# One ODE kernel on eight cores: drive sums moved to GpSimd, bank fills laid earlier, and coupling loads and copies re-ordered

## The diff under test

- `drive`'s running sums inside a cell are made by GpSimd (`bridge`, one copy and six additions of 128x128), where TensorE made them in 14 matmuls on a held operand; TensorE then lays them into a bank with one matmul a block.
- The banks' base of `drive` is laid in round 0 and not after the rounds; the base of the reference stays there. Both of p's fills are laid in round 3, where the second came between the bases.
- The reference path is that of round 1 instead of 2. Its coupling sums are split over rounds 1 and 2, and ScalarE takes them from the bank after the rounds.
- The coupling's load is asked for after GpSimd has asked for two of its four gathers.
- The fp16 copies of the coupling leave the rounds: two chunks ahead of them, one inside round 0, and the fourth by GpSimd behind the sweep's matrices.
- The first march, the blends of `drive` and the scans are interleaved on VectorE; the row index takes two instructions less.
- In the sweep, stage 3 has one addition less (folded into the constant of `cubic`), and the two additions that begin `y` stand behind the last cell steps.

The diff, without the hunks that only declare tensors and semaphores:

```diff
@@ -26,7 +26,7 @@
 K = T // L
 KB = K // NB
 ROUNDS_ON_PATH = 4
-REFERENCE = 2
+REFERENCE = 1
 MARCH = 2
 SPAN = T // MARCH
 PER_SPAN = K // MARCH
@@ -49,6 +49,7 @@
 
 POINT_SHARE = [scaled(r) for r in REACH[:3]]
 OWN_LIFT = scaled(1.0 + REACH[0])
+OWN_LAST = scaled(MEAN_SHARE + REACH[3])
 LAST = scaled((MEAN_SHARE * (OWN_LIFT - REACH[0] + 2.0 * BEGIN * POINT_SHARE[1] + 0.5 * BEGIN * POINT_SHARE[2]) - 1.0) / BEGIN)
 
 SHIFT = ALPHA / BETA
@@ -93,7 +94,8 @@
 P_REST = sum(a - b for a, b in zip(P_ON_Q, P_HALF))
 
 
-WARM_UP, WARM_CHANGE = 24, 8
+WARM_UP = 24
+ASKED_FIRST = 1
 
 
 SWEEP_BOUND = 8e-2
@@ -153,7 +155,7 @@
         p_rest_eye = sb("p_rest_eye", [P, P], FP16)
         ones = sb("ones", [P, P])
         drive, plain_drive = (sb(n, [P, NC, T]) for n in ("drive", "plain_drive"))
-        drive_half = sb("drive_half", [P, NC, T], FP16)
+        drive_half, bridge = (sb(n, [P, NC, T], FP16) for n in ("drive_half", "bridge"))
         own_sum = sb("own_sum", [P, NC, MARCH])
         push = sb("push", [P, NC, MARCH])
         at = sb("at", [P, NC, MARCH + 1])
@@ -317,6 +320,7 @@
             for b, cs in sets:
                 sp.dma_start(x_t[:, cs], x[:, cs]).then_inc(x_loaded[b], 16)
             sp.dma_start(eye[:], identity).then_inc(eye_loaded, 16)
+            sp.wait_ge(gather_asked, 1)
             for b, cs in sets:
                 sp.dma_start(coup[:, cs], coupling[:, cs]).then_inc(coup_loaded[b], 16)
 
@@ -388,8 +392,8 @@
                     a.activation(by_half(less_sum), halves(of_drive), ACT.Copy, scale=-L * DT).then_inc(less_sum_ready, 1)
                 if r == REFERENCE:
                     a.activation(tanh_ref[:], pair[:, :, 1:], ACT.Tanh, scale=0.5).then_inc(tanh_ref_ready, 1)
-                    act.wait_ge(ref_summed, 1)
-                    a.activation(sums_ref[:], of_ref, ACT.Copy).then_inc(ref_ready, 1)
+            act.wait_ge(ref_summed, 1)
+            a.activation(sums_ref[:], of_ref, ACT.Copy).then_inc(ref_ready, 1)
 
             def take_p(h):
                 act.wait_ge(p_fill_ready, h + 1)
@@ -485,14 +489,6 @@
                     m = t.matmul(of_lean[:, c], lean_eye[j][:], drive_half[:, c, eighths(j)], start=c == j == 0, stop=c == NC - 1 and j == L - 1)
                 m.then_inc(cells_driven, 1)
 
-            def bridge(h, runs):
-                to = in_cells(filled[h], 0)
-                rows = in_cells(drive_half, h)
-                if runs[0] == 0:
-                    t.matmul(filled[h], nought[:], drive_half[:, :, steps(h)], start=True, stop=False)
-                for i in runs:
-                    t.matmul(to[:, :, :, i + 1:], step_eye[:], held(rows[:, :, :, i:i + 1], NC, KB, L - 1 - i), start=False, stop=False)
-
             def shares(to, steps_of, last):
                 cells = to.rearrange("p c (k j) -> p (c k) j", j=L)
                 rise = steps_of.rearrange("p c k -> p (c k)").unsqueeze(2).unsqueeze(3)
@@ -517,9 +513,17 @@
                         m = t.matmul(level[:, :, j:j + 1], bump_eye[j - 1][:], rise, start=False, stop=True)
                 m.then_inc(p_fill_ready, 1)
 
-            def base(h):
+            def base_of_drive(h):
                 t.matmul(sums[h], eye[:], drive[:, :, steps(h)], start=True, stop=False)
+
+            def base_of_reference(h):
                 t.matmul(in_cells(sums[h], 0), eye[:], held(sums_ref[:, :, h * KB:(h + 1) * KB].unsqueeze(3), NC, KB, L), start=False, stop=False)
+
+            def reference_sums(chunks):
+                for c in chunks:
+                    for j in range(NC):
+                        m = t.matmul(of_ref[:, c], coup[:, j, P * c:P * (c + 1)], tanh_ref[:, j], start=c == j == 0, stop=c == j == NC - 1)
+                return m
 
             pe.wait_ge(eye_loaded, 16)
             pe.wait_ge(lean_eyes_ready, 1)
@@ -542,36 +546,36 @@
                 t.matmul(into, p_eye[:], p_sum[:, :, 1:], start=False, stop=True).then_inc(sums_w_ready, 1)
                 if r == 0:
                     drive_of_cells(NC - 1)
+                    for h in range(NB):
+                        base_of_drive(h)
+                elif r == 1:
                     pe.wait_ge(fill_eyes_ready, 1)
-                    bridge(0, range(L - 1))
-                elif r == 1:
+                    pe.wait_ge(bridged, L - 1)
                     pe.wait_ge(less_sum_ready, 1)
-                    shares(filled[0], less_sum[:, 0], False)
-                    bridge(1, range(2))
-                elif r == 2:
-                    bridge(1, range(2, L - 1))
-                    shares(filled[1], less_sum[:, 1], False)
+                    for h in range(NB):
+                        t.matmul(filled[h], step_eye[:], bridge[:, :, steps(h)], start=True, stop=False)
+                        shares(filled[h], less_sum[:, h], False)
                     pe.wait_ge(tanh_ref_ready, 1)
                     for b in range(SETS):
                         pe.wait_ge(coup_loaded[b], 16)
                     pe.wait_ge(twice_lean_ready, 1)
-                    for c in range(NC):
-                        for j in range(NC):
-                            m = t.matmul(of_ref[:, c], coup[:, j, P * c:P * (c + 1)], tanh_ref[:, j], start=c == j == 0, stop=c == j == NC - 1)
-                    m.then_inc(ref_summed, 1)
+                    reference_sums(range(1))
+                elif r == 2:
+                    reference_sums(range(1, NC)).then_inc(ref_summed, 1)
                 else:
                     pe.wait_ge(p_low_ready, 1)
                     pe.wait_ge(p_part_ready, 1)
                     pe.wait_ge(p_bump_ready, 1)
-                    pe.wait_ge(sweep_eyes_ready, 1)
+                    pe.wait_ge(bump_eyes_ready, 1)
                     fill_p(0)
+                    pe.wait_ge(ref_ready, 1)
+                    fill_p(1)
             pe.wait_ge(q_part_ready, 1)
             for h in range(NB):
                 shares(filled[h], q_part[:, h], True).then_inc(fill_ready, 1)
-            pe.wait_ge(ref_ready, 1)
-            base(0)
-            fill_p(1)
-            base(1)
+            for h in range(NB):
+                base_of_reference(h)
+            pe.wait_ge(sweep_eyes_ready, 1)
 
             pe.wait_ge(consts_set, 2)
             with pe.While(keep_on(pe)):
@@ -594,7 +598,7 @@
                                 pe.wait_ge(point_half_ready[h], i)
                                 t.matmul(into, p_of_q[k - 1][i][:], point_half[i - 1][:, h], start=False, stop=False, skip_group_check=True)
                         if k == 0 and h == 0:
-                            pe.wait_ge(half_ready, NC * SETS)
+                            pe.wait_ge(half_ready, NC)
                         pe.wait_ge(shift_ready[h], k + 1)
                         for c in range(NC):
                             for j in range(NC):
@@ -615,7 +619,8 @@
 
                 for h in range(NB):
                     pe.wait_ge(q_end_ready[h], 1)
-                    base(h)
+                    base_of_drive(h)
+                    base_of_reference(h)
 
                 pe.wait_ge(p_miss_ready, NB)
                 for j in range(CELL):
@@ -674,7 +679,8 @@
             for j in range(PER_SPAN):
                 m = g.memset(ramp[:, j:j + 1], (2 * j + 1) / PER_SPAN)
             m.then_inc(ramped, 1)
-            g.memset(nought[:], 0.0)
+            in_cell = bridge[:].rearrange("p c (k j) -> p c k j", j=L)
+            g.memset(in_cell[:, :, :, 0], 0.0)
             g.memset(again[:], 1)
             g.memset(left[:], float(SWEEPS))
 
@@ -682,6 +688,8 @@
             for c in range(NC):
                 g.indirect_dma_start(out=near_rows[:, c], out_offset=None, in_=table,
                                      in_offset=bass.IndirectOffsetOnAxis(ap=row[:, c:c + 1], axis=0)).then_inc(gathered[c], 16)
+                if c == ASKED_FIRST:
+                    pool.sem_inc(gather_asked, 1)
 
             def scaled_eye(to, scale):
                 return g.tensor_scalar(to[:], eye[:], float(scale), None, ALU.mult)
@@ -696,17 +704,26 @@
                     g.memset(array[:, :, 0:1], 0.0)
             for j in range(1, L // 2 + 1):
                 scaled_eye(bump_eye[j - 1], -j * (L - j) / L / L)
-            scaled_eye(eye_half, 1.0)
+            scaled_eye(eye_half, 1.0).then_inc(bump_eyes_ready, 1)
+
+            pool.wait_ge(drive_half_ready, NC)
+            g.tensor_copy(in_cell[:, :, :, 1], drive_half[:, :, eighths(0)]).then_inc(bridged, 1)
+            for j in range(2, L):
+                pool.wait_ge(bridged, j - 1)
+                g.tensor_tensor(in_cell[:, :, :, j], in_cell[:, :, :, j - 1], drive_half[:, :, eighths(j - 1)], ALU.add).then_inc(bridged, 1)
+
             scaled_eye(minus_eye, -1.0)
-            scaled_eye(p_kept_eye, P_KEPT)
             for k in range(1, STAGES):
                 scaled_eye(begin_eye[k - 1], BEGIN if k == 1 else -0.5 * BEGIN if k == 2 else -1.5 * BEGIN)
```

(117 more changed lines are left out.)

## The program it belongs to

```python
def reference(x, cond, coupling, bias):          # x: (8, 256, 512)
    # first layer: each of the 512 columns of cond picks two neighbouring columns of x and blends them
    ix = (cond + 1.0) * 0.5 * (512 - 1)
    x0 = floor(ix); w1 = ix - x0; w0 = 1.0 - w1  # indices are clipped to 0..511
    x = x + w0[:, None, :] * x[..., x0] + w1[:, None, :] * x[..., x0 + 1]
    # second layer: 256 Runge-Kutta steps (DT = 0.01) of q and p, driven by x; trace of q is added
    def _derivative(q, p, drive, coupling, bias):
        dq = q - q ** 3 / 3.0 - p + drive + tanh(q) @ coupling.T + bias
        dp = EPSILON * (q + ALPHA - BETA * p)
        return (dq, dp)
    ...                                          # RK4, then clip of q and p to +-20
    return x + q_trace
```

## Where the time went without the edit

| what | us |
|---|---|
| median of 3 runs | 86.64 (86.64 to 87.84) |
| the profiled execution, its own time | 86.86 |
| its span, slowest core (core 7) | 85.1 |
| spans of the eight cores | 81.3 to 85.1 |
| PE busy on core 7 | 63.6 (75%) |
| DVE (VectorE) busy | 56.9 (67%) |
| ACT (ScalarE) busy | 35.5 (42%) |
| POOL (GpSimd) busy | 26.1 (31%) |

### Profiler output for the unedited kernel

One profiled execution on the slowest core, in us unless ns is written; L12 is line 12 of the kernel. 1 busy time (PEld: TensorE's weight loads), 2 busy tenths in 40 slices (PEclk: granted clock), 3 DMA queues, 4 the chain that ended last, 5 costly groups with the idle time before them and its releaser, 6 DMA issues. The chain is left out here.

```text
span 85.1 us, 1533 instructions; the slowest of 8 cores (81.3 to 85.1 us)
## 1 busy us (share of the span) xinstructions
PE 63.6 (75%) x522; PEld 42.6 (50%) x522; DVE 56.9 (67%) x151; ACT 35.5 (42%) x89; POOL 26.1 (31%) x81
## 2 busy tenths in 40 slices
PE   4999000899937987999989999997871999552930
PEld 4998000895626973654637466553441347330410
DVE  0707869806999918260068855999999999887350
ACT  6008949601606024050593996998700000920000
POOL 7378989989899940000000000000000000000000
PEclk9999965555999995559999999999999579985555
DMA  0489981000000000000000000000000000000033
GB/s 2 9 218 387 270 310 73 0 8 4 0 0 0 8 0 0 0 0 0 0 4 0 0 8 0 0 0 0 0 0 0 0 8 0 4 0 0 0 123 123
DMA packets 1480, 3.31 MB, mean 39 GB/s; under 512 B 320, under 2 KB 448, under 8 KB 1472
## 3 DMA queue, kind: packets, MB, share of 16 engines
q1 hardware_dynamic: 1152, 2.17, 8.9%
q0 software_dynamic: 320, 1.05, 3.8%
HBM read 2.69 MB, written 0.52 MB: 38 GB/s over the span
## 5 line engine op out<-in xcount | busy, mean ns | idle before, releaser
L601 PEld LDWEIGHTS bank<-shift,coup_half 128*128 128x128 f16 x128 | 7.4, 98 | 4.8 <-DVE shift L867 2.5
L601 PE MATMUL bank<-shift,coup_half 128*128 128x128 f16 x128 | 8.5, 219 | 1.0 <-DVE shift L867 0.4
L475 PE MATMUL bank<-ones 128*128 128x128 f32 x48 | 7.2, 322 | 1.2 <-POOL ones L670 1.2
L483 PE MATMUL bank<-drive_half,eighth_eye 128*128 128x32 f16 x32 | 2.6, 239 | 6.9 <-ACT drive_half L362 6.9
L475 PEld LDWEIGHTS bank<-ones 128*128 128x128 f32 x48 | 7.0, 236 | 1.2 <-POOL ones L670 1.2
L521 PE MATMUL bank<-drive,eye 128*128 128x512 f32 x8 | 5.8, 812 | 2.4 <-DVE q_end L724 2.4
L454 ACT ACTIVATE norm_tmp<-change 128x1024 f32<-128x1024 f32 x1 | 1.1, 1057 | 11.2 <-DVE change L927 11.2
L483 PEld LDWEIGHTS bank<-drive_half,eighth_eye 128*128 128x128 f16 x32 | 2.2, 127 | 7.0 <-issue 7.0
L522 PE MATMUL bank<-sums_ref,eye 128*128 128x512 f32 x8 | 5.0, 709 | 0.0
L422 ACT ACTIVATE tanh_q<-point 128x512 f32<-128x512 f32 x6 | 3.7, 622 | 2.4 <-DVE point L898 1.3
L683 POOL DMA_INDIRECT near_rows<-table,row x4 | 4.0, 1000 | 2.4 <-DVE row L736 1.6
(11 more groups left out here) (217 smaller groups left out, 167.5 us busy)
## 6 DMA issues: line engine op xcount, KB each, us to landing
coup<-coupling SPq DMA_DIRECT2D x2, 512.0 KB, 9.5
x_t<-x SPq DMA_DIRECT2D x2, 256.0 KB
out<-y SPq DMA_DIRECT2D x2, 256.0 KB, 2.0
eye<-identity SPq DMA_DIRECT2D x1, 64.0 KB
near_rows<-table,row POOLq DMA_INDIRECT x4, 7.6
small_t<-small SPq DMA_DIRECT2D x1, 4.0 KB, 1.7
```

Of the source, the lines that this page charges most:

```text
L475: t.matmul(unread, ones[:], ones[:], start=True, stop=True)
L483: t.matmul(of_drive[:, c], eighth_eye[:], drive_half[:, c, eighths(j)], start=c == j == 0, stop=c == NC - 1 and j == L - 1)
L601: m = t.matmul(into[:, c], coup_half[:, j, P * c:P * (c + 1)], shift[:, h, j], start=False, stop=c == j == NC - 1, skip_group_check=k > 0)
```

## Expected

GpSimd's list was to become the gate of the sweep; coupling sums 2.0 us sooner, stage 3's 0.9 and the tail's 0.3 made 3.2 us, less 0.7: 86.64 - 2.5 = 84.1 us, 8 times in 10 between 81.6 and 86.6.

## Timing with the edit

Slower: a run takes 3.8% more time than it did.

| | before | after |
|---|---|---|
| median, us | 86.64 (86.58 to 87.84, 4 runs) | 90.32 (89.58 to 90.67, 4 runs) |
| ratio after / before, 95% interval | | 1.038 (1.027 to 1.049) |
| profiled execution: span of the slowest core | 85.1 (core 7) | 88.8 (core 2) |
| spans of the eight cores | 81.3 to 85.1 | 85.7 to 88.8 |
| PE / DVE / ACT / POOL busy, slowest core | 63.6 / 56.9 / 35.5 / 26.1 | 64.0 / 54.3 / 35.6 / 33.0 |

A forecast was written before the change was run, and what follows sets the result against it.

The forecast's parts named there:

- The gate: Entrance of the sweep's loop: GpSimd's last constant comes at about 40.2 us, and the loop opens only then.
- half drive complete, GpSimd may start: Ahead of GpSimd's list: it waits for the half drive, expected at 16.95 us or a little later, taken as 17.
- copy and six additions: Drive's inner sums on GpSimd: seven small operations of some 0.6 us, 4.2 us together.
- rest of the list, the coupling copy included: GpSimd's list from minus_eye to its last memset, 17.05 us, plus a 128x512 copy of about 2 us.
- last memset to first tanh: At the sweep's entrance: last constant at 40.2 us, first tanh at 40.6.
- the strongest way to the other side: Before the sweep: TensorE waits 4 us, clock falls to 1.2 GHz, two stages grow 4 us; about 88 us.
- charged 0.7 us: Deduction for TensorE idling before the sweep and starting at the lower clock, and coupling landing later before ScalarE's work.
- its main case: Whole kernel: loop opens at 40.2 us, coupling sums 2.0 us sooner, time 84.1 us; faster by over 2% 0.60.
- The rounds: Ahead of the sweep: expected to end 1 to 2 us sooner, despite 3 us of base matmuls in round 0.
- ready for the sweep: TensorE before the sweep: expected to be ready at 38 to 41 us.
- 0.9 us from stage 3: In the sweep: stage 3 loses two additions of 0.61 us on busy VectorE; about 0.9 us should arrive.
- 0.3 from the tail: End of the sweep: moved y of 1.28 us gives 0.3 us, since TensorE answers nearly as late.

## Review

### Why the prediction was wrong

**The main cause.** The changed kernel took 90.3 us because GpSimd, which was made to wait for the half drive (`drive_half`, ScalarE's fp16 copy of `drive`) and then to make drive's inner sums, reached the end of its list at 43.7 us in place of 30.7, and the last memset of that list opens the sweep's loop for ScalarE and TensorE. ScalarE idled 5.1 us and TensorE 3.8 us at that entrance, and TensorE then ran the sweep's first matmuls at 1.2 GHz. With nothing moved but that memset and the two ahead of it, to where GpSimd stood idle, the kernel took 84.3 us, 3.2% under the kernel before; with the inner sums put back on TensorE it took 85.5 us.

**The gate was named, and placed 3.5 us too early.** The forecast had GpSimd's last memset as what opens the loop, at 40.2 us, the sum of the first three terms below; it was 43.7. The terms, each against what the trace shows:

| term | forecast, us | measured, us |
|---|---|---|
| half drive complete, GpSimd may start | 17 | 19.7 |
| copy and six additions | 4.2 | 6.0 |
| rest of the list, the coupling copy included | 19 | 18.0 |
| last memset to first tanh | 0.4 | 1.4 |

The first two are the step that failed, by 2.7 and 1.8 us; the third gave back 1.0.

The half drive was taken to be complete when it was before, at 16.95 us or a little later; it was at 19.62. Of these 2.7 us, 1.5 lie in the blends of `drive` on VectorE, the last of which ended at 18.04 in place of 16.49: the first gather's data was used at 13.55 in place of 12.19. The other 1.1 us are ScalarE's order. It makes the half drive behind the first pair's tanh, square and two exponentials, and that pair, which VectorE's march yields, now stood behind blends, so its tanh went from 13.53 to 17.16 us and the half drive was complete 1.58 us after the last blend, in place of 0.46. With the march put back ahead of the blends alone it was 0.46 again, on all eight cores within 0.01 us, GpSimd's last memset came at 41.9 us and the kernel took 89.1 us, 1.3 less, though the intervals of the two ratios overlap (1.012 to 1.033 and 1.027 to 1.049).

Why the gathers came later is open. In the three traces with the coupling's load where it was, the latest core used its first gather at 12.7 to 12.8 us; in the five with the load behind two gathers, at 13.2 to 13.95. But the cores of any one run lie 1.2 to 3.1 us apart, and no run changed that order alone.

The additions were costed at some 0.6 us each, the price of scaled identities with one input; with two inputs, one of them strided, they took 0.78 to 1.0. The Trainium skill says in GPSIMD Engine Reference, section Engine selection, that elementwise work with two inputs is about twice as slow on GpSimd as on VectorE. The trace agrees in kind, with a wider gap at this small size: VectorE adds a 128x128 tile (float32) in 0.29 us where GpSimd took 0.78 (float16).

The last term was read too low, from ScalarE's 0.38 us ahead of the first tanh in the kernel before. There the gate had long been open, and what it showed was the loop's entry hidden behind other work. With the gate last, the first tanh starts 1.5 us after the start of the last memset: 43.62 to 45.12, and 41.93 to 43.44, 43.28 to 44.78, 41.67 to 43.17 in three more kernels, and 1.50 or 1.51 us on each core of the changed one.

**The clock was named as the strongest way to the other side, and charged 0.7 us; it cost 2.46.** The first coupling sums took 1.91 us in place of 1.05, at a granted clock of 0.50 from 46 to 50 us, after TensorE had stood idle for 3.8 us. With 14 matmuls of ones in that wait the clock stayed at 1.00 and the kernel took 88.1 us, 2.3 less. The Trainium skill describes this in TensorE: Matmul & The Clock Gate, Part 1: the lower clock is the default, and activity releases it. The traces agree, on the side of the fall as well. The forecast named this as its strongest way to a slower kernel (TensorE waits 4 us, the first two stages grow by 4 us, about 88 us) and set it beside its main case as something separate. They were one event: a later gate is also a longer idle time, and both were paid, the first tanh 2.5 us later than before and the first stage 2.5 us longer. In the main case itself, with the loop open at 40.2 us and TensorE ready at 38 to 41, a small charge was not unreasonable: in the kernel before with spare work on GpSimd, TensorE idled 0.45 to 2.13 us on six cores and their first coupling sums took 1.05 us all the same. On the eight cores of the changed kernel it idled 2.8 to 4.4 us, and all had slow ones. The coupling landing later, the other reason for the 0.7, held nothing: ScalarE began to copy its second half at 13.72 us in place of 12.57, and then still waited 2.4 us for the first pair.

**The rounds did not end sooner.** The forecast had them end 1 to 2 us sooner; round 3's tanh came at 33.05 us in place of 31.53, 1.5 later. What was expected of the coupling copies and the reference sums leaving their places was there: from round 1's tanh to round 3's it took 6.8 us (26.24 to 33.05) in place of 9.7 (21.86 to 31.53), 2.9 less. But the first pair's tanh was 3.6 us later, behind the blends and the later first gather, and round 0 took 0.7 us more (9.1 in place of 8.3), in which `drive`'s base now ran for 3.75 us on TensorE (how much of the 0.7 is the base's was not tested). TensorE was ready for the sweep at 41.5 us, just outside the forecast 38 to 41, and 42.9 before. That compares the two slowest cores; over all eight it was 39.7 to 41.5 against 39.2 to 42.9, so the latest core gained and the middle ones did not.

**The sweep's edits were sized rightly.** Forecast were 0.9 us from stage 3 and 0.3 from the tail; the slowest cores' traces show 1.00 and 0.26, and the kernel before with these edits alone took 1.1% (0.1 to 2.1%) less, about 1.0 us. On four cores of the changed kernel that were not the slowest the tail, from the long scan on, took 15.8 to 15.9 us and not 15.0: on these four the granted clock from 70 to 74 us was 0.50 to 0.53, on the other four 1.00.

**The sum.** Of the 6.2 us between 84.1 and 90.3, the first tanh accounts for 4.5 (45.1 and not 40.6) and the clock for 1.8 (2.5 and not 0.7); together 6.3, of which the sweep's edits, a little better than forecast, give back 0.1.

### What to carry to other kernels

When work is handed to an engine that looked idle, read its whole list in program order up to the last instruction that anyone waits for: a wait near its front moves everything behind it, and a semaphore at its tail, here constants that nothing needed for another 30 us, can become the entrance of the main stage. Put what others wait for ahead of an engine's first late wait, which here made a loss of 3.8% into a gain of 3.2%. And price a late gate and TensorE's clock as one case: where the gate can come later, TensorE idles longer in the same case, and the matmuls behind it are priced by the durations of a stretch of the same kernel at the lower clock.

### What the hardware did that was not expected

- A semaphore raised behind two indirect DMAs in GpSimd's program did not hold the coupling's load back behind them. On core 2 SyncE's queue waited 0.9 us and issued the load at 3.44 us, before the first of GpSimd's four gathers is shown to begin (3.65 us), and the last of them begins at 7.61:

```profile
3.44 0.80 SPq L325 DMA_DIRECT2D coup<-coupling  x2
```

```profile
3.65 1.16 POOL L689 DMA_INDIRECT near_rows<-table,row  x1 [1.21 <-DVE row L750]
```

  The load was asked for 0.8 us later than before the change, and no more. So here an increment that stood behind GpSimd's work in the program, and wasn't attached to it, didn't say that the work was under way.
- The loop's entrance has a price of its own that shows only when its last wait ends late: 1.5 us from the start of the releasing memset to the first tanh, in four kernels, against 0.4 us of idling where the wait was long over.
- With spare work on GpSimd in the kernel before, seven of the eight cores had TensorE idle at the loop's entrance, and only the core with the longest idling, 2.5 us, had slow first coupling sums (1.69 us; 1.05 on the seven others). One core is enough to set the time of all, so its clock is part of the price of a wait.
